# Three GINE layers in one graph network kernel: VectorE's add and register load moved ahead of the one-hots of an item's step

### What does this kernel compute?

```python
src, dst = (edge_index[0], edge_index[1])
for l in range(W1.shape[0]):                       # 3 layers
    e = edge_attr @ W_lin[l] + b_lin[l]            # 50000 x 32 @ 32 x 128
    msg = jax.nn.relu(x[src] + e)
    agg = jax.ops.segment_sum(msg, dst, num_segments=n)
    h = x + agg
    h = jax.nn.relu(h @ W1[l] + b1[l]) @ W2[l] + b2[l]
    ...                                            # batch norm, relu
```

### Which lines change?

In `message`, VectorE's part of an item's step, the load of group and slot into registers and the add of ring rows and product come first. The fp32 one-hot of the destinations and the first two bf16 one-hots (`between()`) come behind them. `accumulated` and the remaining bf16 one-hots follow as before. No operation is added or left out.

```diff
                     def message(i, s, turn, s4, turn4, between):
                         n = done + i
-                        if not isinstance(i, int) or i >= 4:
-                            v.wait_ge(gi["o_ready"], done + i - 3)
-                        v.tensor_tensor(hots[s4], iota.unsqueeze(1).broadcast_to([P, SUBS, P]),
-                                        rel_all[:, bass.ds(i, 1), :].rearrange("p a j -> p (a j)").unsqueeze(2).broadcast_to([P, SUBS, P]),
-                                        ALU.is_equal).then_inc(gi["hot_done"], 1)
-                        between()
                         _, (g, slot) = nc.values_load_multi_w_load_instructions(
...
                         v.wait_ge(gi["e_ready"], n + 1)
                         v.tensor_tensor(vs[:, s, :].rearrange("p (j d) -> p j d", j=SUBS), E,
                                         ring[:, bass.ds(slot, 1), :, :].rearrange("p a j d -> p (a j) d"), ALU.add).then_inc(gi["added"], 1)
+                        if not isinstance(i, int) or i >= 4:
+                            v.wait_ge(gi["o_ready"], done + i - 3)
+                        v.tensor_tensor(hots[s4], iota.unsqueeze(1).broadcast_to([P, SUBS, P]),
+                                        rel_all[:, bass.ds(i, 1), :].rearrange("p a j -> p (a j)").unsqueeze(2).broadcast_to([P, SUBS, P]),
+                                        ALU.is_equal).then_inc(gi["hot_done"], 1)
+                        between()
```

### Where does the old version spend its time?

How to read it: one execution, slowest core, us unless ns; L and a number is a source line. 1 busy time by engine, 2 the same in 40 slices (tenths; PEclk the granted TensorE clock), 3 DMA queues, 4 the chain that set the end, 5 groups by cost and what they waited for, 6 DMA issues and landing times. The chain is left out here.

```text
span 4034.3 us, 100428 instructions
## 1 busy us (share of the span) xinstructions
PE 3616.5 (90%) x23162; PEld 2635.3 (65%) x23163; DVE 2823.0 (70%) x6963; ACT 1645.7 (41%) x3239; POOL 2372.2 (59%) x2434
## 2 busy tenths in 40 slices
PE   6999999996999976997789976999767999999996
PEld 3677777774666654555546554565646888888893
DVE  5788888886777776664466644666447888888884
ACT  3566666664666662221222213122133333333334
POOL 4455555554777737777577775777734444444430
PEclk7999999996999988997689966999578999999998
DMA  4333333332333323222222222222223443333320
GB/s 124 83 99 100 100 98 100 101 97 58 87 88 87 87 49 94 68 68 70 58 70 69 69 69 61 69 69 69 69 64 103 109 109 109 108 107 107 108 84 16
DMA packets 286511, 338.57 MB, mean 84 GB/s; under 512 B 60096, under 2 KB 233315, under 8 KB 286019
## 3 DMA queue, kind: packets, MB, share of 16 engines
q0 software_dynamic: 91616, 214.95, 19.8%
q1 hardware_dynamic: 140625, 94.68, 8.8%
q10 hardware_dynamic: 54162, 27.77, 2.4%
HBM read 321.09 MB, written 16.07 MB: 84 GB/s over the span
## 5 line engine op out<-in xcount | busy, mean ns | idle before, releaser
L1357 POOL DMA_INDIRECT shared<-source_rows_narrow,gine_idx x1056 | 1050.2, 995 | 390.4 <-issue 320.9
L1621 POOL DMA_INDIRECT shared<-source_rows,idx_all x416 | 429.5, 1032 | 508.9 <-DVE vs L1742 354.3
L802 POOL DMA_INDIRECT shared<-source_rows,idx_all x488 | 464.0, 951 | 378.6 <-PE psum L852 263.7
L1477 DVE TENSOR_TENSOR vs<-psum,shared 128x512 f32<-128x512 f32 x366 | 253.2, 692 | 460.6 <-SPq L1326 201.8
L1061 POOL DMA_INDIRECT shared<-source_rows_narrow,gine_idx x392 | 373.1, 952 | 152.3 <-issue 108.3
L1646 PE MATMUL psum<-weight_all,pm 128*128 128x256 f32 x1664 | 377.0, 380 | 0.0
L1371 PE MATMUL psum<-gine_lin,ea 32*128 32x128 f32 x2928 | 215.8, 370 | 151.5 <-DVE vs L1477 113.5
L1646 PEld LDWEIGHTS psum<-weight_all,pm 128*128 128x128 f32 x1664 | 308.6, 190 | 39.0
L1535 ACT ACTIVATE sm<-vs 128x512 f32<-128x512 f32 x180 | 113.4, 630 | 516.6 <-DVE vs L1477 472.1
L1371 PEld LDWEIGHTS psum<-gine_lin,ea 32*128 32x128 f32 x2928 | 135.3, 217 | 287.6 <-DVE vs L1477 143.3
L1535 ACT ACTIVATE pm<-vs 128x512 f32<-128x512 f32 x186 | 117.2, 630 | 503.5 <-DVE vs L1477 490.5
(11 more groups left out here) (296 smaller groups left out, 7859.3 us busy)
## 6 DMA issues: line engine op xcount, KB each, us to landing
rel<-rel_rows SPq DMA_DIRECT2D x244, 128.0 KB
ea<-in_edge_attr_tiles SPq DMA_DIRECT2D x416, 64.0 KB
ea<-in_edge_attr ACTq DMA_DIRECT2D x366, 64.0 KB
shared<-source_rows_narrow,gine_idx POOLq DMA_INDIRECT x1448
shared<-source_rows,idx_all POOLq DMA_INDIRECT x904
rel<-quad_rel_rows SPq DMA_DIRECT2D x104, 128.0 KB
source_rows<-ACC SPq DMA_DIRECT2D x12, 512.0 KB, 2.9
source_rows_narrow<-TMP SPq DMA_DIRECT2D x24, 256.0 KB, 2.4
```

What stands on the lines that cost most here:

```text
L802: pool.indirect_dma_start(out=gath[:, i % 4, j, 0:width], out_offset=None, in_=dram, in_offset=bass.IndirectOffsetOnAxis(ap=idx_all[:, i, ...
L1357: pool.indirect_dma_start(out=ring[:, g % RING, j, :], out_offset=None, in_=table1, in_offset=bass.IndirectOffsetOnAxis(ap=gine_idx[:, g, ...
L1477: v.tensor_tensor(vs[:, s, :].rearrange("p (j d) -> p j d", j=SUBS), E, ring[:, bass.ds(slot, 1), :, :].rearrange("p a j d -> p (a j) d"), ...
L1621: pool.indirect_dma_start(out=gath[:, q % 4, j, :], out_offset=None, in_=table, in_offset=bass.IndirectOffsetOnAxis(ap=quad_idx[:, q, j:j ...
```

### How long did it take before?

| | before |
| --- | --- |
| median of three runs, us | 4042.22 (4037.49 to 4045.13) |
| profiled execution, its own time, us | 4036.08 |
| span of the profile, us | 4034.3 |
| granted TensorE clock over the span | 0.915 |
| TensorE matmuls busy, share of the span | 3616.5 us, 90% |
| VectorE busy | 2823.0 us, 70% |
| ScalarE busy | 1645.7 us, 41% |
| GpSimd busy | 2372.2 us, 59% |
| gathers of the GINE layers (line 1357) | 1056 indirect DMAs |
| idle time of VectorE just before the adds of line 1477 | 460.6 us over 366 adds |

### Faster or slower?

The edit cost 3.3% of the run time.

The changed kernel takes 4174.36 us (median of four runs, 4173.04 to 4175.88) against 4039.85 us (4034.85 to 4045.13) for the kernel before in the same comparison. The ratio is 1.0334, 95% interval 1.0321 to 1.0347: slower by 134.5 us. The profiled execution has a span of 4173.0 us.

A forecast was written before the change was run, and what follows sets the result against it. The prediction took a TensorE-VectorE loop of some 4.5 us a step to bound each layer's first 80 items: plus 69 us, about 18 back, net 50 a layer, 150 for three, 4,192 us; likeliest 4,195, range 4,110 to 4,390.

The forecast's parts named there:

- What bounds the stage before: First 80 items of a layer, before: TensorE bounds at 3.46 us a step; gathers also pace it, 277 becoming about 295 us.
- The loop and its path: First 80 items: product, add, fp32 one-hot, two bf16 ones, accumulation, third one-hot, its three matmuls close some 4.5 us.
- The first stage: A layer's first 80 items: some 364 us instead of about 295, plus 69 us a layer.
- the sum of 150: Whole kernel: net 50 us a layer, 150 us for three layers.
- What comes back: The 42 items after the first 80: 126 us on VectorE, 134 us of gathers, against about 150; about 18 us back.
- The clock: First 80 items: TensorE's grant may fall as to 0.61; half speed adds several hundred us; partial fall possible, full unlikely.
- The prediction's strongest rival: First 80 items: one-hots off TensorE's path, gathers alone bound both versions, time stays 4,042 us; within 0.2% given 0.05.

### Why the prediction had the direction and the size, and where its path was wrong

The main cause: VectorE's add in a step needs TensorE's product of that step, and TensorE, which runs in order, reaches the next product only after the selections that need VectorE's bf16 one-hots. Before, two of three one-hots were made ahead of the add, while TensorE was in the step before; the change puts them behind the add and the fp32 one-hot. An ordinary step went from 3.46 to 4.35 us, the first stage of layer two (its first 80 items, in which TensorE also builds rows) from 296.5 to 358.4 us. With the two bf16 one-hots put back at the head, and all else as changed, the step was 3.47 us again and the kernel took 4056.44 us instead of 4174.36.

**What bounds the stage before.** The prediction had TensorE as the bound at 3.46 us a step, which is right, and put the 18 us between 80 such steps and the measured 295 us down to the pace of GpSimd's gathers, which is so in part. In mid-stage the products at 2172.77 and 2201.52 us stand eight steps apart, 28.75 us: six steps of 3.46, one of 3.86 with four transposes, one of 4.11 with a fourth bf16 one-hot. Eighty items of that are 287.5 us, TensorE's own work. The rest lies in the first sixteen items, which took 65.8 us instead of 57.5; VectorE waited there 14.9 us for gathered rows to land. The forecast did not suffer, as it started from the measured 295.

**The loop and its path.** The prediction summed some 4.5 us: product to add, add, fp32 one-hot, two bf16 one-hots, accumulation, third one-hot, its three matmuls. The size was close and the path was wrong, so the nearness of the size was luck. The loop leaves VectorE at the first bf16 one-hot: 0.69 us product to add, 0.61 to the fp32 one-hot, 0.60 to the first bf16 one, 0.40 to TensorE's start, 2.05 for nine matmuls, 4.35 us. Two orders told the paths apart. With the fp32 one-hot moved behind the bf16 ones, which leaves VectorE's sum the same, the step fell to 3.77 us. With the fp32 one-hot at the head, a path through the third one-hot would have left TensorE's 3.46, and the step was 3.77 too. VectorE's pieces also follow one another more closely than their durations say: 0.61, 0.60, 0.26, 0.26 and 0.20 us from start to start, where the prediction took 0.73, 0.73, 0.35, 0.35 and 0.56. With these times its own path, closed by 0.40 us to TensorE's load of the third one-hot and 0.75 us to the next product, comes to 3.77 us. A step of 3.77 us left the kernel's time unchanged with both of these orders (4039.32 and 4037.25 us, against 4037.82 before), so the right prices along that path would have forecast about no change. Prices 0.7 us too high made up for a path 0.6 us too short.

TensorE's share of that loop can be set beside a page of the Trainium skill. In the kernel after, the selections of one one-hot (three matmuls, each with its weight load) start 0.65 us after those of the one before, or 217 ns for each matmul, at a granted clock of 1.00:

```profile
2232.56 0.81 PE L1389 MATMUL psum<-shared 128*128 128x512 bf16 x3
...
2233.21 0.81 PE L1389 MATMUL psum<-hot_t,shared 128*128 128x512 bf16 x3
```

For 512 columns the Trainium skill ("TensorE: Matmul & The Clock Gate", section "Back-to-back issue gap") states about 131 ns for each matmul in a sustained stream of weight loads and matmuls, and N / 2.4 + 2.5 ns, 216 ns, for an isolated one at full clock. The trace agrees with the second figure, although these matmuls are a stream; the first does not hold here, and the measured 217 ns decides.

**The first stage.** Forecast 295 to 364 us, plus 69 a layer; measured 296.5 to 358.4, plus 61.9, in layer two, plus 68.4 in the first and 62.9 in the third. The mean step over items 10 to 77 is 4.45 us, not 4.55, and the stage 358 us, not 364. Over three layers the term came out 14 us smaller than forecast, and it is most of the 15.5 us by which the sum of 150 was too high.

**What comes back.** Forecast 18 us a layer, as 26 groups of gathers are left when the first stage ends; measured 151.2 - 132.3 = 18.9 us in layer two, 21 and 19 us in the others. The time is right; two small misses in it cancel, as 24 groups (96 gathers) were left, which GpSimd issued every 1.34 us and not every 1.29, with 7.4 us of waits for a free ring slot among them. Net 43 to 48 us a layer instead of 50, 134.5 us instead of 150.

**The clock.** The prediction gave a partial fall of the clock a chance and did not put it in the sum. It did not come: with TensorE busy for 278.33 of 340 us inside the stage the granted clock stayed at 1.00. TensorE's idle time there comes as about 0.9 us once a step. In the second stretch the granted clock was 0.65, against 0.61 before. That window, kernel after, in the row below (stretch, length, busy PE, PEld, DVE, ACT, POOL, clock, DMA, GB/s):

```profile
2090.00:2430.00 340.00, 278.33 (x1937) 164.54 (x1973) 177.37 (x465) 57.62 (x94) 227.53 (x238) 1.00 0.23 61
```

**The way to no change.** The prediction's strongest rival was that gathers alone bound both versions, so that a longer step is hidden. For the change itself it was wrong, but it is a real threshold. The gathers of layer two take 454.9 us from first to last before. With an ordinary step of 3.77 us the first stage took 313.3 us and the layer 445.8 us from first to last add, against 447.7 before: that is hidden, and both kernels with that step took the time of before. With a step of 4.35 us it is 358.4 + 132.3 = 490.7 us, which is not.

**A term that the prediction did not have.** With the new order in the items without bf16 one-hots alone (the second stage) the kernel took 4050.65 us against 4037.82, 13 us more. There gathers start inside fp32 one-hots about twice as often and so last longer, and they are what paces that kernel. The order with the fp32 one-hot last has the same second stage, with gathers of 1.02 us in the mean, and took 4039.32 us all the same: in its first stages they last 0.96 us, against 0.99 before, and its 1056 gathers are busy for 1040.3 us. In the changed kernel as a whole the gathers are busy for 1035.6 us in sum, less than the 1050.2 us before. Those of its second stages last 1.02 us in the mean, against 0.985 before, some 3.5 us a layer, and GpSimd waits 7.4 us for ring slots in that stretch of layer two. That this hides the cost there is argued, not measured alone.

### What carries over to other kernels?

When two in-order engines feed each other, an operation that needs nothing of the partner's present step belongs ahead of the one that waits for it; behind it, it joins the loop. To find the loop's length, take each buffer that the waiting engine needs, add the time until it is ready, by start-to-start times, to that engine's own remaining queue from there, and take the longest sum. Here it was the first bf16 one-hot's, not that of the other engine's whole program. Then compare the longer stage with what runs beside it: here a third of a microsecond a step was free under the gathers, and nine tenths cost 134 us.

### What did the runs show of the hardware?

A gather of 128 rows that GpSimd issues while VectorE runs an operation with two SBUF inputs (the fp32 one-hot, 0.68 us) can last longer. In the second stages of the run with the new order there alone, 166 gathers overlap an fp32 one-hot and last 1.10 us in the mean, up to 1.43. The other 179 last 0.944, and none of them more than 0.947 us, though 79 of them overlap the add, which is as long (0.69 us) but has one input in PSUM. In the second stages before, it is 142 gathers with a mean of 1.04 us and 203 with 0.944. Why the later one-hot meets the starts of more gathers was not tested; it follows the landing of a gather, and so perhaps stays in phase with their issue.

The Trainium skill ("GPSIMD Engine Reference", section "1. Specifications") lists GpSimd's SBUF interfaces as shared with VectorE, with contention for VectorE instructions in a 2-port perf mode or with two SBUF inputs. The trace agrees, with the numbers above: 0.26 us in the mean for a gather that starts inside an fp32 one-hot, and none for the add. No run moved the one-hot's inputs, so the port itself was not tested apart from the overlap.
